# Where GpSimd builds the second layer's constants: in the first layer's routing, or at the second block's entry

**Trace summary.** How to read it: one execution, slowest core, us unless ns; L and a number is a source line. 1 busy time by engine, 2 the same in 40 slices (tenths; PEclk the granted TensorE clock), 3 DMA queues, 4 the chain that set the end, 5 groups by cost and what they waited for, 6 DMA issues and landing times.

```text
span 593.6 us, 7876 instructions
## 1 busy us (share of the span) xinstructions
PE 455.4 (77%) x2605; PEld 349.8 (59%) x2605; DVE 448.4 (76%) x675; ACT 243.9 (41%) x497; POOL 386.2 (65%) x251
## 2 busy tenths in 40 slices
PE   3745978879910796888888885997974999989683
PEld 3733857667610563444444442787964899978572
DVE  6694544435606959999999995899699777898974
ACT  2314565665604345555545543450461233212240
POOL 6607746646621317888888888591198799999407
PEclk9976889889975697999999998998998799989987
DMA  8901101112114079990000000000000000000122
GB/s 231 325 6 40 51 27 50 41 36 42 47 44 122 0 237 123 191 227 0 0 0 0 0 1 0 2 1 10 1 0 1 1 1 1 0 0 1 72 71 72
DMA packets 30277, 30.75 MB, mean 52 GB/s; under 512 B 3523, under 2 KB 25795, under 8 KB 29606
## 3 DMA queue, kind: packets, MB, share of 16 engines
q1 hardware_dynamic: 27750, 25.24, 17.7%
q0 software_dynamic: 2496, 5.12, 3.2%
HBM read 20.37 MB, written 9.97 MB: 51 GB/s over the span
## 4 chain that ended last, share of the span: by engine, by line
DVE 35%; POOL 16%; PE 7%; issue 7%; ACT 3%; DMA 1%; DVEq 1%; SPq 0%; POOLq 0%
DVE g_ffn L1192 10%; DVE l_sr L1196 6%; POOL l_prod L931 6%; DVE l_am L1189 5%; PE l_acc L1406 4%; POOL l_q L938 4%; DVE l_ew L1269 2%; DVE l_prod L1227 1%; DVE l_xs L1251 1%; DVE l_xs L1282 1%; DVE l_sc L1233 1%; POOL l_ew L921 1%; POOL l_sc L943 1%; DVE xn L1227 1%; PE l_acc L1459 1%
## 5 line engine op out<-in xcount | busy, mean ns | idle before, releaser
L1369 PE MATMUL l_acc<-l_Z,l_xs 128*128 128x512 f32 x128 | 66.5, 643 | 27.9 <-POOL l_Z L892 27.9
L888 POOL TENSOR_TENSOR l_Z<-l_Z,l_am 128x1024 f32<-128x1024 f32 x32 | 61.2, 1914 | 38.7 <-DVE g_ffn L1192 38.7
L931 POOL TENSOR_TENSOR l_prod<-l_sc,l_v 128x2048 f32<-128x2048 f32 (+15 forms) x16 | 59.9, 3747 | 5.1 <-ACT l_sc L1097 3.2
L1192 DVE TENSOR_REDUCE g_ffn<-l_Z 128x1024 f32 (+1 forms) x32 | 62.4, 1950 | 0.0
L892 POOL TENSOR_TENSOR l_Z<-l_Z,l_sr 128x1024 f32<-128x1024 f32 x32 | 61.3, 1915 | 0.9 <-DVE l_sr L1198 0.9
L312 POOL DMA_INDIRECT l_y_d<-l_yo,l_dest x39 | 38.8, 994 | 33.8 <-DVE l_yo L674 27.7
L1024 ACT ACTIVATE l_Z<-l_Z 128x1024 f32<-128x1024 f32 x32 | 33.9, 1060 | 64.9 <-POOL l_Z L888 64.9
L308 POOL DMA_INDIRECT l_xg<-l_x_d,l_source x39 | 39.3, 1007 | 30.8 <-DVE l_dest L638 19.2
L1369 PEld LDWEIGHTS l_acc<-l_Z,l_xs 128*128 128x128 f32 x128 | 22.7, 197 | 55.5 <-POOL l_Z L892 34.8
L668 DVE TENSOR_TENSOR l_fu<-l_sg,l_mo 128x256 f32<-128x256 f32 x39 | 16.4, 421 | 43.8 <-ACT l_sg L519 43.2
L1437 PE MATMUL l_lg<-l_xh,ph 128*128 128x256 f32 (+1 forms) x128 | 49.1, 384 | 0.0
(11 more groups left out here) (289 smaller groups left out, 1293.7 us busy)
## 6 DMA issues: line engine op xcount, KB each, us to landing
l_x_d<-xn SPq DMA_DIRECT2D x8, 256.0 KB, 4.7
a_qkv_d<-l_sc SPq DMA_DIRECT2D x2, 1024.0 KB, 4.8
x_res<-in_x SPq DMA_DIRECT2D x4, 256.0 KB, 3.6
l_wgu<-in_gating SPq DMA_DIRECT2D x1, 1024.0 KB, 8.1
l_wgu<-in_up SPq DMA_DIRECT2D x1, 1024.0 KB, 10.5
l_phi_raw<-in_phiT SPq DMA_DIRECT2D x1, 1024.0 KB, 6.3
g_ffn<-l_y_d SPq DMA_DIRECT2D x4, 256.0 KB, 4.3
xn<-l_y_d SPq DMA_DIRECT2D x4, 256.0 KB, 4.5
```

The lines of the kernel that those rows point to most:

```text
L888: nc.gpsimd.tensor_tensor(zhalf(v), zhalf(v), over_slots(am, v), ALU.subtract).then_inc(zs, 1)
L931: nc.gpsimd.tensor_tensor(prod[:, k, :, off:], sc[:, t:t + 1, off:].broadcast_to([P, HD, SEQ - off]), vv[:, :, 0:SEQ - off], ALU.mult).the ...
L1192: nc.vector.tensor_reduce(bh, zhalf(v).rearrange("p n s -> p s n"), AX.X, ALU.max).then_inc(mx, 1)
L1369: last = nc.tensor.matmul(acc_p[:, n, :], xs[:, k, :], Z[:, k, n * BANK:(n + 1) * BANK], start=False, stop=True, skip_group_check=True)
```

**Starting point.**

- median of 3 runs: 595.35 us (592.13 to 596.09)
- profiled execution, its own time: 595.66 us
- its span: 593.6 us
- TensorE busy: 455.4 us, 77%
- VectorE busy: 448.4 us, 76%
- GpSimd busy: 386.2 us, 65%
- ScalarE busy: 243.9 us, 41%
- mean granted TensorE clock: 0.908

**Reference program.**

```python
xn = _layernorm(x)
s = _L0_attn_ref(xn, ...)           # attention over 256 tokens
g = _silu(_L0_ffn_ref(xn, ...))     # top-2 of 8 experts, softmax-weighted
x = x + s * g
xn = _layernorm(x)
s = _L1_attn_ref(xn, ...)           # 16 heads, attention to shifted positions, gated
# _L1_ffn_ref, a soft mixture of 64 experts with 32 slots each:
logits = (jnp.einsum('tzd,ed->tze', x, phi_w) + phi_b).reshape(t, z, n, p)
D = jax.nn.softmax(logits, axis=3)
C = jax.nn.softmax(logits, axis=2)
X_tilde = jnp.einsum('tznp,tzd->npd', D, x)     # clip, layernorm, tanh follow
Y = jnp.einsum('tznp,npH->tzH', C, Y_tilde)     # Y_tilde: one 128x128 expert each
x = x + s * _silu(Y)
```

**Modification.** The building of `zero`, `identb`, `onerow`, `same_slot` and `rows` goes from the first block's GpSimd stream to the second's, behind `centre` and ahead of `rstd`. With it goes the transfer that puts the bias into partitions 96 to 98 of `rows`: SyncE now issues it as the first thing of the second block, after a wait for the building to end. TensorE waits for both before its first use of `zero` and `rows`.

```diff
@@ first block, SyncE
                         sp.wait_ge(phib_back, 48)
-                        sp.wait_ge(consts, 3)
-                        sp.dma_start(rows[96:99, :], pbd).then_inc(phib_back, 16)
-                        sp.wait_ge(phib_back, 64)
@@ first block, GpSimd
-                        nc.gpsimd.memset(zero[:, :], 0.0)
-                        nc.gpsimd.tensor_copy(identb[:, :], ident[:, :])
-                        link(nc.gpsimd.memset(onerow[:, :], 0.0))
-                        link(nc.gpsimd.memset(onerow[96:99, :], 1.0))
-                        link(nc.gpsimd.memset(same_slot[:, :, :], 0.0))
-                        for n in range(XPT):
-                            link(nc.gpsimd.affine_select(out=same_slot[:, :, :], in_=same_slot[:, :, :], compare_op=ALU.not_equal, fill=1.0,
-                                                         base=-n * SLOTS, pattern=[[0, XPT], [-1, SLOTS]], channel_multiplier=1))
-                        link(nc.gpsimd.memset(rows[:, :], 0.0))
-                        for n in range(3):
-                            link(nc.gpsimd.affine_select(out=rows[32 * n:32 * n + 32, :], in_=rows[32 * n:32 * n + 32, :], compare_op=ALU.not_equal,
-                                                         fill=1.0, base=0, pattern=[[0, NX], [1, SLOTS]], channel_multiplier=-1))
-                        pool.sem_inc(consts, 1)
@@ second block, SyncE
                     def _(sp):
+                        sp.wait_ge(consts, 2)
+                        sp.dma_start(rows[96:99, :], pbd).then_inc(rows_back, 16)
                         for n in range(Y_SLOTS):
                             sp.wait_ge(y_stored[n], 16 * len(range(n, ROUTED, Y_SLOTS)))
                         for g in range(GROUPS):
@@ second block, GpSimd
                         nc.gpsimd.tensor_scalar(centre[:, :], ident[:, :], -1.0 / D, None, ALU.add).then_inc(consts, 1)
+                        (the lines taken out of the first block, unchanged)
+                        pool.sem_inc(consts, 1)
                         for g in range(GROUPS):
@@ second block, TensorE
                         pe.wait_ge(kg_out, 2 * GROUPS)
+                        pe.wait_ge(consts, 2)
+                        pe.wait_ge(rows_back, 16)
                         for n in range(4):
                             nc.tensor.matmul(acc_p[:, n, :], zero[:, :], rows[:, n * BANK:(n + 1) * BANK], start=True, stop=True, skip_group_check=True)
```

More of the change, by code:

```diff
@@ L805, in layer1_block @@
                 (lgb_ready, exb, sum_ready, fours_ready, twos_ready, sum2_ready, den_ready, inv_ready, ct, yb_ready, yb_out, pv_prod, pv_add, pv_low,
-                 att_ready, att_back, gated, proj, silu2, fin, out_stored, wout_loaded) = map(sem, (
+                 att_ready, att_back, gated, proj, silu2, fin, out_stored, wout_loaded, rows_back) = map(sem, (
                     "lgb_ready", "exb", "sum_ready", "fours_ready", "twos_ready", "sum2_ready", "den_ready", "inv_ready", "ct", "yb_ready", "yb_out", "pv_prod", "pv_add", "pv_low",
-                    "att_ready", "att_back", "gated", "proj", "silu2", "fin", "out_stored", "wout_loaded"))
+                    "att_ready", "att_back", "gated", "proj", "silu2", "fin", "out_stored", "wout_loaded", "rows_back"))
                 group_of = lambda buf, g: buf[:, GT * g:GT * g + GT, :]
@@ L876, in _ @@
                         nc.gpsimd.tensor_scalar(centre[:, :], ident[:, :], -1.0 / D, None, ALU.add).then_inc(consts, 1)
+                        nc.gpsimd.memset(zero[:, :], 0.0)
+                        nc.gpsimd.tensor_copy(identb[:, :], ident[:, :])
+                        link(nc.gpsimd.memset(onerow[:, :], 0.0))
+                        link(nc.gpsimd.memset(onerow[96:99, :], 1.0))
+                        link(nc.gpsimd.memset(same_slot[:, :, :], 0.0))
+                        for n in range(XPT):
+                            link(nc.gpsimd.affine_select(out=same_slot[:, :, :], in_=same_slot[:, :, :], compare_op=ALU.not_equal, fill=1.0,
+                                                         base=-n * SLOTS, pattern=[[0, XPT], [-1, SLOTS]], channel_multiplier=1))
+                        link(nc.gpsimd.memset(rows[:, :], 0.0))
+                        for n in range(3):
+                            link(nc.gpsimd.affine_select(out=rows[32 * n:32 * n + 32, :], in_=rows[32 * n:32 * n + 32, :], compare_op=ALU.not_equal,
+                                                         fill=1.0, base=0, pattern=[[0, NX], [1, SLOTS]], channel_multiplier=-1))
+                        pool.sem_inc(consts, 1)
                         for g in range(GROUPS):
```

**Outcome.** The kernel now needs 1.4% more time.

The changed kernel takes 602.95 us (median of 4 runs, 602.49 to 605.01) against 595.5 us for the kernel before (4 runs, 592.13 to 596.09). The ratio, formed over all runs, is 1.0144, with a 95% interval from 1.0099 to 1.0188, so it is 1.4% slower, or 8.6 us by the ratio (0.0144 x 595.5; from 5.9 to 11.2 us by the interval). The two medians alone are 7.5 us apart. The profiled execution spans 600.4 us, 6.8 us more than before; it is the fastest of its four runs (602.49 us), while the profiled one of the kernel before (595.66 us) lies above its median.

A forecast was written before the change was run, and what follows sets the result against it. The prediction took VectorE's routing, held by GpSimd's fills, and the second block's entry, waiting for the loads, as what matters: +13.2 - 4.5 = +8.7 us on 595.35 gives 604.0 us, range 600.0 to 608.5.

The forecast's parts named there:

- The price of the entry: Second block's entry: loads of expert results go out 13.2 us later, behind centre (0.56 us), the 12.3 us build and one issue.
- nothing would fill the gap: Second block's entry: no other work could fill the 13.2 us by which the loads of expert results come later.
- The relief of the routing: First layer's routing: VectorE's three operations lose 5.1 us of waiting for GpSimd's fills; 4.5 us counted, as TensorE's folding matmuls then come last.
- The way to the other side: Expert loop: starting earlier, it gets a better granted clock than 0.89 and gives back another 7 us, ending near 597 us.

**Why the prediction was right.**

**The main cause.** The changed kernel is 1.4% slower (602.95 against 595.5 us) because in the second block SyncE waits for GpSimd's 12.8 us of building (`centre` and the constants, from 169.64 to 182.45 us) before it issues the loads of the expert results, with which the block begins. The first load goes out 13.40 us after the entry instead of 0.07 us. With SyncE's wait put behind the loads, and nothing else changed, it took 594.05 us, the same as the kernel before (ratio 1.0001).

**The price of the entry, forecast at 13.2 us: right.** It was summed from `centre`, the build's length in the routing and one issue, as the time by which the first load would come later. The trace shows 13.33 us (13.40 less 0.07). With the constants built in both places, so that only the price is left, the kernel took 606.93 us against 594.52 us, which is 12.4 us by the medians and 13.3 us by the ratio of 1.0223. That nothing would fill the gap was right in the main: ScalarE's wait for the loads grew by 12.47 us, from 13.88 to 26.35 us.

**The relief of the routing, forecast at 4.5 us: right in size and in cause.** The forecast read from operations that ended with GpSimd's fills (the three instructions that write the identity pattern into `rows`) that VectorE waited for them. Its three small operations there went from 1.42, 2.14 and 2.46 us to 0.29 us each, 5.15 us in all. The first gather came 4.43 us earlier, since VectorE then waited 0.56 us for TensorE's folding matmuls, as had been foreseen. The relief reached the end: building the constants a second time in the routing cost 4.7 us by the ratios (1.0223 against 1.0144), 4.0 us by the medians.

That wait for TensorE is not a fixed cost. The last four folding matmuls took 0.99 us in the changed kernel and 0.58 us in the kernel before with memsets in place of the fills:

```profile
23.46 0.99 PE L341 MATMUL l_at<-cols,l_bqb 128*128 128x1 f32 x4
```

```profile
23.14 0.58 PE L357 MATMUL l_at<-cols,l_bqb 128*128 128x1 f32 x4
```

There, and with SyncE's loads issued first, `bprime` waited for nothing, and the first gather came at 40.41 and 40.40 us, some 5.1 us earlier than before, although the routing's matmuls are the same in all three. Each kernel has one trace, so which of the two is the common case isn't shown, nor is what makes these matmuls faster: the granted clock reads 1.00 of full speed in both, from 22.6 to 24.5 us.

**What the stall is.** With four memsets in place of the three fills in the kernel before, so that GpSimd was busy as long (to 26.27 us), none of the three operations stalled, and the kernel took 591.02 us, 3.9 us less than before by the ratio. So it isn't a busy GpSimd that holds VectorE, but an instruction of a certain kind: the fill reads SBUF and writes it, the memset only writes it. That the read is what counts is the likeliest reading; other differences between the two instructions weren't taken apart. Among the routing's operations beside the fills, only those with two tensor inputs in SBUF waited: between the stalled ones the reduction over `q`, with one input, took 0.29 us beside a fill, and so did the subtraction ahead of them, which has one of its two inputs in PSUM:

```profile
19.64 0.29 DVE L581 TENSOR_TENSOR l_z<-l_yb,l_m 128x128 f32<-128x128 f32 x1
21.42 0.29 DVE L585 TENSOR_REDUCE l_first<-l_q 128x16 f32<-128x128 f32 x1
```

The Trainium skill's page "SBUF — State Buffer", section "Who interferes with whom", has this rule: a VectorE instruction with two SBUF inputs contends with a GpSimd instruction that reads SBUF, not with one that only writes it, and `tensor_reduce` doesn't contend on trn2. The traces agree: 2.46 us beside a fill, 0.29 us beside a memset, 0.29 us for the reduction beside a fill.

**Why the entry was not dearer still.** Because the build runs alone there: VectorE has no work until the loads land, so the fills stall nobody. When the loads were put first, the fills ran beside VectorE's mix (the weighted sum of the expert results that were loaded), eight of whose operations then took 7.48 us where 2.28 us would be usual, and the same stall cost 4.5 of the 16.89 us from the entry to the first `rstd`. So undoing SyncE's order wins 8.5 us and not 13.3.

**Sum.** The forecast was +8.7 us, from +13.2 and -4.5. The trace has +13.33 us at the first load and -4.43 us at the first gather, +8.9 us; the whole kernel lost 8.6 us by the ratio, 7.5 us by the medians and 6.8 us between the two profiled runs. That forecast and ratio agree to 0.1 us is luck in part: the expert loop between the two places was 1.56 us shorter, which the forecast didn't have. (The 13.3 and 4.7 us by the ratios add up to 8.6 us by the way they are formed, and are no second check.)

**The way to the other side did not come.** It was that an earlier expert loop would run at a better granted clock and give back 7 us. The loop was 1.56 us shorter, at a granted clock of 0.88 against 0.89 before. Nor does that show an effect of the relief: two kernels with the same loop and the first gather at the same time (40.40 us with the loads first, 40.41 us with the memsets) took 127.54 and 130.40 us from there to the entry.

**What to carry to other kernels.**

A wait put first in a queue that issues transfers delays every transfer behind it, also those that don't need what is waited for: price it by what the queue's next transfers feed (here they came 13.3 us later, and 8.5 us were won back by the order alone), and issue the independent loads first. Work on an idle engine isn't free if it reads SBUF while VectorE runs small operations with two SBUF inputs: three fills of 2.35 us cost 5.15 us of VectorE's time on the path to the first gather, and the same stall came again (4.5 us) when the fills ran beside such work in the second block. Look for operations that end just as another engine's instruction ends; here a form that only writes (memsets in place of the fills) left no stall.

**What had not been expected.**

- The fills left VectorE little room in between. With SyncE's loads put ahead of its wait, the three fills ran from 173.41 to 180.98 us and were hardly stretched themselves (7.57 us against 7.33). VectorE began its mix at 174.42 us and from then on got only two operations done for each fill: one that took until 0.13 us past the fill's end (1.47 us from its start beside the first fill, 2.42 us beside the second and the third) and one more of 0.34 us, before the next fill held it again.
- The expert loop varied from 127.54 to 130.40 us between kernels whose loop has the same instructions (130.16 before, 128.60 after, 129.83 with the constants built twice). TensorE's granted clock over it was 0.88 to 0.90, and TensorE's busy time in it 98.65 to 101.66 us, in the same order as the loop's length. A shift of 1 to 2 us there, between one trace and another, is no sign of an effect of a change. What sets it in each run stays open.
- A memset of 32 x 2048 bf16 on GpSimd took 1.80 us, as long as one of 128 x 2048 (1.80 us): the partitions left out save nothing.
